# A two-layer decoder on one core: keys, values and experts as three float32r products, and a written-out order of steps

### Which function is being tuned?

```python
# x and ctx: (16, 128, 128) float32
x = x + self_attention(layernorm(x), 16 heads of 8, causal)           # stage self0
x = x + cross_attention(layernorm(x), ctx, 8 heads of 64) + bo        # stage cross0: k = ctx @ Wk, v = ctx @ Wv
x = x + ternary_ffn(layernorm(x), weight)                             # stage ffn
x = x + self_attention(layernorm(x), 16 heads of 8, causal, clipped)  # stage self1
x = x + cross_attention(layernorm(x), ctx, 16 heads of 64)            # stage cross1: k, v from ctx again
# stage moe: 8 experts, every token through all of them
w = renormalised(softmax(x @ gate_w + gate_b), threshold 0.1)
x = x + sum(w[:, e:e+1] * (x @ expert_w[e] + expert_b[e]) for e in range(8))
```

### What does the change do?

Every operand of the keys, values and experts is cut on the chip into a high part, which is the operand copied to float32r by ScalarE, and a low part, which is the difference (VectorE or GpSimd). The weights and the context are cut once near the start, and the normalised input of the experts is cut for each sequence. A product is then three float32r matmuls added up in PSUM: low by high, high by low, high by high. Keys are made for two sequences at a time, 256 columns each, where each of the two `k` steps of a pair of sequences makes half of the blocks; so the scores of an even sequence need both `k` steps of the pair. Values stay at one sequence and 512 columns. `Plan` no longer chooses: `ORDER` lists the steps of each engine, and `Plan` only assigns PSUM banks along that order.

```diff
-                    four_pairs(i, name, L.k_w, u, cT_all[:, i, :])
+                    two_sequences(L, i, name, u)
...
-                    pe.matmul(bank(i, name)[:], cT_all[:, i, :], L.v_w[:, 512 * u:512 * (u + 1)], start=True,
-                              stop=True).then_inc(x_full, 1)
+                    values(L, i, name, u)
...
+            def two_sequences(L, i, name, c):
+                pair, hi = slice(i & ~1, (i & ~1) + 2), high[f"{L.letter}_k"]
+                lo, x_hi, x_lo = low[f"{L.letter}_k"], cT_hi[:, pair, :], cT_lo[:, pair, :]
+                for m in range(2):
+                    at = P * (4 * c + 2 * (i % 2) + m)
+                    block, out_ = slice(at, at + P), bank(i, name)[:, 2 * P * m:2 * P * (m + 1)]
+                    pe.matmul(out_, lo[:, block], x_hi, start=True, stop=False)
+                    pe.matmul(out_, hi[:, block], x_lo, start=False, stop=False)
+                    last = pe.matmul(out_, hi[:, block], x_hi, start=False, stop=True)
+                last.then_inc(x_full, 1)
+
+            def values(L, i, name, c):
+                hi, lo = (w[:, 512 * c:512 * (c + 1)] for w in (high[f"{L.letter}_v"], low[f"{L.letter}_v"]))
+                x_hi, x_lo = cT_hi[:, i, :], cT_lo[:, i, :]
+                pe.matmul(bank(i, name)[:], x_lo, hi, start=True, stop=False)
+                pe.matmul(bank(i, name)[:], x_hi, lo, start=False, stop=False)
+                pe.matmul(bank(i, name)[:], x_hi, hi, start=False, stop=True).then_inc(x_full, 1)
...
-                        last = pe.matmul(group(i, name)[:, 512 * half:512 * (half + 1)], moe_xnT[:],
-                                         wt["m_w"][:, 4 * half:4 * half + 4, :].rearrange("p e d -> p (e d)"),
-                                         start=True, stop=True)
+                        pe.matmul(out_, moe_lo[:], hi, start=True, stop=False)
+                        pe.matmul(out_, moe_hi[:], lo, start=False, stop=False)
+                        last = pe.matmul(out_, moe_hi[:], hi, start=False, stop=True)
...
+            def low_part(engine, name):   # once for each weight and each part of the context
+                engine.wait_ge(hi_ready[name], 1)
+                engine.tensor_tensor(low, whole(name), high_part(name).bitcast(F32), ALU.subtract)
+            def high_copy(name):
+                act.wait_ge(loaded[CUT[name]], load_count(CUT[name]))
+                act.activation(high_part(name), whole(name), ACT.Copy).then_inc(hi_ready[name], 1)
+            def moe_parts(i):             # once for each sequence, moe_low on VectorE likewise
+                act.activation(moe_xnT[:], xT, ACT.Copy)
+                act.activation(moe_hi[:], xT, ACT.Copy).then_inc(moe_high, 1)
...
-                name = ready[0] if engine == "SP" else max(ready, key=lambda n: tail[n] + FORWARD.get(n, 0) - LATER[at[n]] + STAY * (...))
+        for engine, codes in ORDER.items():
+            for a, b in zip(codes[::2], codes[1::2]):
+                name = names[len(CODES) * CODES.index(a) + CODES.index(b)]
+                self.order[engine].append((seen[name], name))
```

More of the change, by code:

```diff
@@ L7 @@
 F32 = mybir.dt.float32
+F32R = mybir.dt.float32r
 BF16 = mybir.dt.bfloat16
@@ L35, with __init__ @@
 class Step:
-    def __init__(self, engine, weight, after, again, bank, until, parts, once):
-        self.engine, self.weight, self.bank, self.parts, self.once = engine, weight, bank, parts, once
+    def __init__(self, engine, cost, after, again, bank, until, parts, once):
+        self.engine, self.cost, self.bank, self.parts, self.once = engine, cost, bank, parts, once
         self.until = () if until is None else (until,) if isinstance(until, str) else tuple(until)
-        self.after = [(a, 0) if isinstance(a, str) else a for a in after]
-        self.again = [(a, 1) if isinstance(a, str) else a for a in again]
+        self.needs = [since(a, 0) if isinstance(a, str) else a for a in after]
+        self.needs += [ago(a, 1) if isinstance(a, str) else a for a in again]
@@ L51, in all_steps, with since, ago, second @@
+def since(name, first):
+    return name, lambda i: i if i >= first else None
+def ago(name, n):
+    return name, lambda i: i - n if i >= n else None
+def second(name):
+    return name, lambda i: i | 1
+def second_ago(name, n):
+    return name, lambda i: (i | 1) - n if i >= n else None
 def all_steps():
     steps = {}
-    def add(name, engine, weight, after=(), again=(), bank=None, until=None, parts=1, once=False):
-        steps[name] = Step(engine, weight, after, again, bank, until, parts, once)
@@ L57, in fill, with add @@
[L57 to L62, removed]
+    def add(name, engine, cost, after=(), again=(), bank=None, until=None, parts=1, once=False):
+        steps[name] = Step(engine, cost, after, again, bank, until, parts, once)
@@ L63, in norm, with fill @@
+    def fill(name, cost, after, until, again=(), parts=1, once=False):
+        add(name, "PE", cost, after, again, "X", until, parts, once)
+    def norm(L, source, users, read="xTe"):
+        add(f"{L}.rs", "POOL", 1272, [source], [f"{L}.nm"])
+        add(f"{L}.nm", "ACT", 380, [f"{L}.rs"], [f"{L}.un" if L == "ffn" else f"{L}.xT"])
         if L == "ffn":
-            add(f"{L}.qz", "DVE", 1000, [f"{L}.nm"], [f"{L}.res"])
-            add(f"{L}.un", "ACT", 330, [f"{L}.qz"], [f"{L}.xT"])
-        fill(f"{L}.xT", xT, [f"{L}.un" if L == "ffn" else f"{L}.nm"], f"{L}.xTe", users)
@@ L72, in self_attention @@
[L72 to L76, removed]
+        norm(L, source, [f"{L}.qk", f"{L}.v"])
+        fill(f"{L}.qk", 446, [f"{L}.xTe", loads], f"{L}.qke", [f"{L}.{first}"], 5)
+        add(f"{L}.qke", "ACT", 1200, [f"{L}.qk"])
+        fill(f"{L}.v", 223, [f"{L}.xTe"], f"{L}.ve", [f"{L}.pv"])
@@ L99, in keys_values @@
-            add(f"{L}.ke.{c}", "ACT", 505, [f"{L}.k.{c}"])
+            fill(f"{L}.k.{c}", 660, [*context, f"{k_w}.lo"], f"{L}.ke.{c}", [second_ago(f"{L}.s1.{c}", AHEAD[L])])
+            add(f"{L}.ke.{c}", "ACT", 486, [f"{L}.k.{c}"])
         for c in range(chunks):
[L101 to L106, removed]
+            fill(f"{L}.v.{c}", 650, [*context, f"{v_w}.lo"], f"{L}.ve.{c}", [ago(f"{L}.pv.{c}", AHEAD[L])])
@@ L107, in cross_attention @@
+            add(f"{L}.ve.{c}", "ACT", 484, [f"{L}.v.{c}"])
+    def cross_attention(L, source, chunks, following, biased, k_w, v_w, loads):
+        keys_values(L, chunks, k_w, v_w)
+        norm(L, source, [f"{L}.q.{c}" for c in range(chunks)])
         for c in range(chunks):
-            fill(f"{L}.q.{c}", 900, [f"{L}.xTe", loads], f"{L}.qe.{c}", [f"{L}.s1.{c}"])
-            add(f"{L}.qe.{c}", "ACT", 505, [f"{L}.q.{c}"])
+            fill(f"{L}.q.{c}", 893, [f"{L}.xTe", loads], f"{L}.qe.{c}", [f"{L}.s1.{c}"])
+            add(f"{L}.qe.{c}", "ACT", 487, [f"{L}.q.{c}"])
@@ L118, in cross_attention @@
[L118 to L125, removed]
@@ new lines, in cross_attention @@
+            add(f"{L}.wT.{c}", "ACT", 914, [f"{L}.t.{c}"], [f"{L}.pv.{c}"])
+            fill(f"{L}.pv.{c}", 873, [f"{L}.wT.{c}", f"{L}.ve.{c}"], f"{L}.oTe.{c}", [f"{L}.y"])
+            add(f"{L}.oTe.{c}", "ACT", 486, [f"{L}.pv.{c}"])
+        fill(f"{L}.y", 893 * chunks, [f"{L}.oTe.{c}" for c in range(chunks)], f"{L}.res")
+        add(f"{L}.res", "DVE", 840, [f"{L}.y", *biased], [f"{following}.rs"])
+    for name, cost in (("x0", 3300), ("first", 300), ("x1", 2300), ("c0", 400), ("b_k", 700), ("b_v", 1300),
+                       ("masks", 2000), ("more", 3300), ("e_k", 1400), ("e_v", 1500), ("x", 1900), ("ctx", 2400), ("self1", 800), ("cross1", 3900), ("moe", 1300)):
+        add(f"in.{name}", "SP", cost, once=True)
@@ new lines, in all_steps @@
+    add("consts", "POOL", 4150, once=True)
+    for name, load, engine, hi, lo in (("ctx0", "c0", "DVE", 530, 610), ("b_k", "b_k", "DVE", 530, 610),
+                                       ("b_v", "b_v", "DVE", 530, 610), ("e_k", "e_k", "POOL", 960, 1900),
+                                       ("e_v", "e_v", "POOL", 960, 1900), ("ctx1", "ctx", "POOL", 1400, 2800),
+                                       ("m_w", "moe", "POOL", 960, 1900)):
+        add(f"{name}.hi", "ACT", hi, [f"in.{load}", "consts"], once=True)
+        add(f"{name}.lo", engine, lo, [f"{name}.hi"], once=True)
@@ new lines, in all_steps @@
+    add("tern.make", "DVE", 2900, ["tern.sum"], once=True)
+    norm("ffn", "cross0.res", ["ffn.y"])
+    fill("ffn.y", 56, ["ffn.xTe", "tern.make"], "ffn.res")
+    add("ffn.res", "DVE", 875, ["ffn.y"], ["self1.rs"])
+    self_attention("self1", "ffn.res", False, "cross1", "in.self1", "in.self1")
+    cross_attention("cross1", "self1.res", 2, "moe", [], "e_k", "e_v", "in.cross1")
+    norm("moe", "cross1.res", ["moe.g", "moe.e"], "xl")
+    add("moe.xl", "DVE", 215, ["moe.xTe"])
+    fill("moe.g", 124, ["moe.xTe", "in.moe"], "moe.w")
@@ new lines, in all_steps @@
+    add("moe.e", "PE", 1300, ["moe.xl", "m_w.lo"], ["moe.sm"], "S", "moe.ml")
+    add("moe.lg", "DVE", 270, ["moe.g"])
```

(196 more changed lines are left out.)

191 lines of the change are left out of this document (123 added, 68 removed), and 22 rows, old and new, of the table FORWARD.

### What did one profiled run look like?

One profiled execution on the slowest core, in us unless ns is written; L12 is line 12 of the kernel. 1 busy time (PEld: TensorE's weight loads), 2 busy tenths in 40 slices (PEclk: granted clock), 3 DMA queues, 4 the chain that ended last, 5 costly groups with the idle time before them and its releaser, 6 DMA issues.

```text
span 547.5 us, 15960 instructions
## 1 busy us (share of the span) xinstructions
PE 516.0 (94%) x5506; PEld 414.3 (76%) x5506; DVE 400.7 (73%) x904; ACT 436.6 (80%) x1154; POOL 383.2 (70%) x566
## 2 busy tenths in 40 slices
PE   4999979899999999999999999999999999999974
PEld 3778657687788888887887978878788877777851
DVE  1655857786879798888878797978887758665553
ACT  3678775889789897998888888989888886898641
POOL 5356547877687879787778788776886756575454
PEclk9999998999999999999999999999999999999987
DMA  6800000000000000000000000000000000000000
GB/s 198 306 2 2 1 1 2 1 3 2 2 1 8 2 7 3 6 2 8 2 6 2 8 1 2 7 2 8 1 7 1 2 6 8 1 6 2 7 6 10
DMA packets 6462, 8.95 MB, mean 16 GB/s; under 512 B 1008, under 2 KB 4848, under 8 KB 6384
## 3 DMA queue, kind: packets, MB, share of 16 engines
q1 hardware_dynamic: 6384, 7.94, 4.4%
HBM read 6.50 MB, written 1.05 MB: 14 GB/s over the span
## 4 chain that ended last, share of the span: by engine, by line
PE 72%; issue 7%; POOL 6%; ACT 5%; POOLq 5%; DVE 4%; DVEq 2%; ACTq 0%
PE X L952 14%; PE S L1008 10%; PE S L995 8%; PE X L1044 8%; PE X L1035 7%; PE X L1092 6%; PE S L982 5%; PE S L1128 3%; POOL w_low_self L572 3%; ACT diff_cross L649 3%; PE X L1055 2%; PE X L1146 2%; PE X L1021 2%; POOL diff_cross L577 2%; POOLq L544 1%
## 5 line engine op out<-in xcount | busy, mean ns | idle before, releaser
L572 POOL TENSOR_TENSOR w_low_self<-w_self 128x1024 f16<-128x1024 f32 x64 | 120.5, 1893 | 47.8 <-ACT w_self L638 32.0
L649 ACT ACTIVATE diff_cross<-S,row_max_cross 128x128 f32<-128x128 f32 x384 | 103.7, 408 | 5.3 <-DVE row_max_cross L769 5.1
L577 POOL TENSOR_TENSOR diff_cross<-diff_cross,e_rec_cross 128x1024 f32<-128x1024 f32 x48 | 91.0, 1897 | 17.4 <-DVE e_rec_cross L778 17.2
L769 DVE TENSOR_REDUCE row_max_cross<-S 128x8 f32<-128x1024 f32 x48 | 58.4, 1218 | 28.7 <-PE S L995 28.6
L776 DVE TENSOR_REDUCE e_sum_cross<-diff_cross 128x8 f32<-128x1024 f32 x48 | 58.3, 1215 | 9.9 <-ACT diff_cross L649 9.9
L658 ACT ACTIVATE w_cross<-S 128x1024 f32<-128x1024 f32 x48 | 50.0, 1048 | 6.5 <-PE S L1008 6.1
L1008 PE MATMUL S<-ident,diff_cross 128*128 128x128 f32 x384 | 49.7, 274 | 5.2 <-POOL diff_cross L577 3.1
L995 PE MATMUL S<-kT_cross,qT_cross 64*128 64x128 f32 x768 | 52.6, 281 | 2.2 <-ACT qT_cross L614 1.1
L1008 PEld LDWEIGHTS S<-ident,diff_cross 128*128 128x128 f32 x384 | 42.9, 141 | 12.8 <-issue 4.4
L796 DVE SCALAR_TENSOR_TENSOR w_self<-S,s_bound 128x1024 f32<-128x1024 f32 x32 | 37.6, 1216 | 19.2 <-PE S L982 19.2
L995 PEld LDWEIGHTS S<-kT_cross,qT_cross 64*128 64x128 f32 x768 | 45.7, 187 | 7.7 <-issue 4.5
(11 more groups left out here) (156 smaller groups left out, 1299.1 us busy)
## 6 DMA issues: line engine op xcount, KB each, us to landing
out_dram<-x_all SPq DMA_DIRECT2D x16, 64.0 KB, 1.5
x_all<-in_x SPq DMA_DIRECT2D x1, 768.0 KB, 6.9
cT_all<-in_ctx SPq DMA_DIRECT2D x1, 768.0 KB, 8.8
e_k<-in_e_k SPq DMA_DIRECT2D x1, 512.0 KB, 4.5
e_v<-in_e_v SPq DMA_DIRECT2D x1, 512.0 KB, 5.5
e_q<-in_e_q SPq DMA_DIRECT2D x1, 512.0 KB, 8.6
e_o<-in_e_o SPq DMA_DIRECT2D x1, 512.0 KB, 10.5
m_w<-in_m_w SPq DMA_DIRECT2D x1, 512.0 KB, 8.8
```

The lines of the kernel that those rows point to most:

```text
L572: pool.tensor_tensor(L.w_low[u][:], L.w[u][:], halves(L.w[u][:]), ALU.subtract)\
L577: pool.tensor_tensor(L.diff[u][:].rearrange("p (h k) -> p h k", h=UNIT), L.e[u][:].rearrange("p (h k) -> p h k", h=UNIT), L.e_rec[:, u, :] ...
L649: last = act.activation(L.e[u][:, P * p:P * (p + 1)], S_[:, P * p:P * (p + 1)], ACT.Exp, bias=L.row_max[:, u, p:p + 1])
L769: dve.tensor_reduce(L.row_max[:, u, :], group(i, turn)[:].rearrange("p (h k) -> p h k", h=UNIT), AX_X, ALU.max, negate=True).then_inc(L.ma ...
```

### How long did it take before?

| quantity | value |
|---|---|
| time, median of 3 runs | 547.83 us |
| span of the profiled execution | 547.5 us |
| TensorE matmuls (PE) busy | 516.0 us (94%) |
| ScalarE (ACT) busy | 436.6 us (80%) |
| VectorE (DVE) busy | 400.7 us (73%) |
| GpSimd (POOL) busy | 383.2 us (70%) |
| chain that ended last, PE's share | 72% |

### What happened to the run time?

Run time went down by 3.5%.

The kernel took 530.64 us, the median of 4 runs (529.94 to 531.34), beside 548.80 us before in the same comparison. The ratio is 0.9647, with a 95% interval from 0.9611 to 0.9683: faster by 3.5%. Put on the 547.83 us of the first three runs, that ratio gives 528.5 us.

A forecast was written before the change was run, and what follows sets the result against it. It took TensorE to bound the kernel nearly everywhere and summed 547.8 - 28 + 2 + 4 - 3 to about 525 us at the cautious end. A fitted order grouping like steps made it 519 us, between 507 and 530.

The forecast's parts named there:

- TensorE as the bound: Nearly the whole kernel: TensorE sets the time, busy 136.37 of 137.00 us between 137 and 274 us.
- 4 us for waits on ScalarE: Shortened middle: ScalarE would stand near 94% of the window, so some new waits were likely, adding 4 us.
- Three passes replace four: a quarter of 112 us goes, 28 us: Key, value and expert steps over sixteen sequences: one-pass float32r matmuls, three for float32's four passes, saving 28 us.
- 2 us delay by the cuts: Start of the kernel: seven cuts delay the first keys and values, which filled TensorE between 14 and 20 us.
- win back 3 us at the ends: Both ends and some new waits: the written-out order could recover idle time, allowed at 3 us.
- the likeliest case: Whole kernel: an order fitted to the new costs that also groups like steps, giving 519 us.
- the step to 519: Whole kernel: from about 525 us at the cautious end to 519 us, by a fitted order grouping like steps.
- The rival of 604 us: Key, value and expert products: float32r no faster than half float32's rate, six passes for four, adding 56 us; slower: 0.04.

### Why was the prediction right, and its main term too large?

The forecast was 519 us, with a range from 507 to 530, and faster. The kernel took 530.6 us: the way was right, the time at the slow edge of the range, 0.6 us beyond it by the median. By the ratio of 0.9647 to the kernel before, put on the 547.8 us that the forecast started from, it is 528.5 us.

**The cause.** The gain is the TensorE time that three float32r passes save over float32's products, on an engine that has no idle time in the middle of the run. In the traces keys, values and experts take 118.4 us of TensorE before and 100.7 us after. With the float32 products put back, and the new order and the cuts kept, the kernel took 548.6 us, a ratio of 0.9994 (0.9978 to 1.0009) to the kernel before: without the products nothing of the gain is left. TensorE was busy 19.5 us longer in that kernel than in the kernel after (517.14 for 497.67 us).

**TensorE as the bound: right.** It is busy for 273.2 of 274 us between 137 and 411 us before, and 273.4 after. The forecast allowed 4 us for waits on ScalarE as TensorE speeds up; TensorE's idle time in that stretch went from 0.8 to 0.6 us, so none came.

**"Three passes replace four: a quarter of 112 us goes, 28 us": the pass count was right, and this is the term that was mis-sized.** With order and cuts kept, the products were worth 17.9 us of time and 19.5 us of TensorE's busy time. By columns at 2.4 GHz the passes fall from 109.2 to 81.9 us, 27.3 less. A float32r matmul takes longer than its columns: 118 ns where 256 columns are 107, and 232 where 512 are 213, against 112 for 107 and 430 for 427 in float32. Over 288 and 240 matmuls that is 7.7 us, against about 2.6 us before, and leaves 22.2 us. Counted from each start to the next, the steps lost 17.6 us. But of the 83 unbroken stretches of float32r matmuls 58 follow a full float32 matmul whose own record is cut short there, by 4.2 us in all, and the first float32r record is longer by about as much; with that put back the products save about 21.8 us, an estimate that agrees with the 22.2. So the part of the shortfall that is accounted for is these 5.1 us by which float32r exceeds its columns more than float32 does. TensorE's busy time fell by 18.3 us in all, so about 3.6 us went to the other matmuls; 1.7 us of it is there too with the order and the cuts alone, and the rest is not sorted. The Trainium skill (TensorE: Matmul & The Clock Gate, Back-to-back issue gap) puts the distance of an isolated matmul to the next at columns / 2.4 + 2.5 ns when the clock is at its upper level, an estimate of 216 ns for 512 columns. The trace shows 232 for float32r, and the measurement decides.

**The allowances beside it.** A 2 us delay by the cuts did not come: TensorE's idle time in the first 137 us fell from 15.95 to 13.27 us. The order was to win back 3 us at the ends, and in the likeliest case more by grouping steps; idle time fell by 1.0 us in the whole span, and the other matmuls did not get shorter. Order and cuts together left the time as it was (a ratio of 0.9994), where the allowances came to 3 us. The terms as written, 547.8 - 28 + 2 + 4 - 3, add up to 522.8 us and not to 525, and the step to 519 had no row under it; neither was met.

**What the forecast missed about the order.** It took the order for a small bonus. It is worth nothing alone, but neither of two kernels with the products and (nearly) the old order had the gain. With the products and the cuts under the order of the kernel before (nine key steps moved for the pairs), the kernel took 587.2 us: TensorE idled 36.8 us of the first 137, much of it waiting for cuts that stood late in the queues, and its granted clock was 0.86 there. With four of the cuts and some key steps moved it took 559.0 us, still slower than before, with 8.8 us of TensorE's idle time between 137 and 411 us. Whether the pairing of keys or the changed durations unsettle the old order stays open.

**The rival of 604 us** (six passes for four) fell for the widths chosen. It called its condition half of float32's rate; six passes mean two for each float32r matmul, which is half of float32's time. It was closer than it seemed for the keys: made for one sequence at a time, they kept a pace of 112 ns for 128 columns, the keys took 68.6 us in place of 38.1 us, and the kernel 564.8 us. A narrow float32r matmul is not slow in itself: five that followed one of 512 columns handed over to the next after 58 to 60 ns.

### What carries over to other kernels?

Price a change of number format by the distance from one matmul's start to the next at the width in use, not by passes: by columns three float32r products save a quarter of these steps, in the traces they saved 15 to 18%, and keys of 128 columns lost time (68.6 us, where float32 took 45.2). Make the float32r matmuls wide. When a matmul's distance to the next looks long, look at the record before it too: part of it may only have changed sides. When the order of work is fixed ahead, a new one-time step must be placed where its consumer does not wait: the same products were worth 3.5% with a fitted order, cost 7% with the old one, and 1.7% with four cuts and some key steps of the old one moved.

### What did the runs show of the hardware?

- The first float32r matmul after a bf16 one takes 201 ns in place of 118 at 256 columns. Float32 shows the same after bf16 (193 ns in place of 112 at 128 columns) and after a matmul of eight columns (513 in place of 430 at 512 columns), so it is not the change of type alone.
- After a full float32 matmul the first float32r one is longer by about as much (314 for 232 ns at 512 columns), but the float32 record before it is shorter (31 ns in place of 112), so the two together take 345 ns, against 344 for the two apart.
- At 128 columns a float32r matmul follows the last one by 112 ns, and at 256 columns by 118: below 256 columns nothing was saved. Behind one of 512 columns, five of 128 columns handed over to the next after 58 to 60 ns.
- In the kernel with the old order, TensorE ran 256 columns in 0.12 us after a wait of 2.86 us, and from 23.17 us on, 1.3 us after that wait had ended, in 0.22 us; the granted clock was 0.65 between 27 and 41 us. With the fitted order the granted clock was 1.00 in the windows from 14 to 137 us. In its first 14 us the window also shows 1.00, but 256 columns took 0.21 us there (10.32 to 10.53 us).
